# Building the score operands of an attention kernel: split with dimensions on partitions, spread by on-chip DMAs

## What was changed

q and k are projected with weights as the stationary operand, so that dimensions come out on partitions: a group of 128 rows is 16 dimensions x 8 heads, 512 tokens wide, and four groups (q and k, each in two halves of heads) make one stack. GpSimd permutes the columns of the q and k weights once per layer so that rows come out dimension by dimension. Layer 0 projects a second time with weights whose halves of a head are swapped, for the rope. ScalarE and VectorE split a group into three bf16 pieces. SyncE issues 24 DMAs per stack, each copying one piece (128 partitions x 512 bf16) to one slot of 16 partitions x 8 heads. Attention starts when the twelve DMAs of the first eight heads have landed, and waits for the other twelve halfway. The factor 1/4 moves from q to the exponentials. Layer 3's output store moves from SyncE to GpSimd.

```diff
+QSLOTS = [(0, 2, 4), (1, 3), (5,)]
+KSLOTS = [(0, 3, 5), (1, 2), (4,)]
...
+        pieces = sb("pieces", [P, 3, 4, N], BF16)
+        QK = [S[0], S[1], S[2], O]
+        QKR = [T[0], T[1], A[0], A[1]]
+        VB = [T[0], A[0]]
...
+                def stack(b, n, gi, piece):          # SyncE
+                    ready = (high_ready, mid_ready, low_ready)[piece]
+                    sp.wait_ge(ready.handle, ready.at(L, b, 4 * n + gi + 1))
+                    half, k = gi // 2, gi % 2
+                    h0 = H * k + 8 * half
+                    for slot in (KSLOTS if k else QSLOTS)[piece]:
+                        sp.dma_start(qkst[D * slot:D * slot + D, h0:h0 + 8, :], pieces[:, piece, gi, :]).then_inc(stacked[half].handle, 16)
...
+                    for n in range(qkvs[L]):
+                        for i in range(6):
+                            for piece in range(3):
+                                gi = i - piece
+                                if 0 <= gi < 4:
+                                    stack(b, n, gi, piece)
...
-            def stacks(L, b, n):                     # GpSimd, 4 copies per tile
...
+            def permute(L, names):                   # GpSimd, once per layer
+                for name in names:
+                    o, to = WCOLS[L][name], PCOLS[L][name]
+                    step.did(pool.tensor_copy(W[:, to:to + U].rearrange("p (g d h) -> p g d h", d=D, h=8),
+                                              W[:, o:o + U].rearrange("p (g h d) -> p g d h", d=D, h=8)))
+                    if L == 0:
...
-            def stacks(L, b, n):                     # ScalarE, 16 copies per stack
...
+            def qkv(L, b, n):                        # ScalarE
+                if L:
+                    act.wait_ge(biasT_ready.handle, biasT_ready.before(L, 1))
+                for gi in range(5):
+                    if gi < 4:
+                        i = 4 * n + gi
+                        if L:
+                            act.wait_ge(qk_psum.handle, qk_psum.at(L, b, i + 1))
+                            act.activation(pieces[:, 0, gi, :], QK[gi][:, :], ACT.Identity,
+                                           bias=biasT[:, bias_at(n, gi)]).then_inc(high_ready.handle, 1)
+                        else:
+                            act.wait_ge(roped.handle, roped.at(L, b, i + 1))
+                            act.activation(pieces[:, 0, gi, :], left[:, gi, :], ACT.Copy).then_inc(high_ready.handle, 1)
+                    if gi:
+                        i = 4 * n + gi - 1
+                        act.wait_ge(left_ready.handle, left_ready.at(L, b, i + 1))
+                        act.activation(pieces[:, 1, gi - 1, :], left[:, gi - 1, :], ACT.Copy).then_inc(mid_ready.handle, 1)
...
             def qkv(L, b, n, src_kv):                # TensorE
...
+                for gi in range(4):
+                    half, name, src = gi // 2, "qk"[gi % 2] + sfx, src_kv if gi % 2 else xnT
+                    for k in range(KC):
+                        x = mm(QK[gi][:, :], wp(L, name, k, half), src[:, k, :], start=k == 0, stop=k == KC - 1)
+                    x.then_inc(qk_psum.handle, 1)
+                    if L == 0:
                         for k in range(KC):
+                            x = mm(QKR[gi][:, :], wp(L, name + "r", k, half), src[:, k, :], start=k == 0, stop=k == KC - 1)
+                        x.then_inc(turned_psum.handle, 1)
...
+            def half_stacked(L, b, n, half):
+                pe.wait_ge(stacked[half].handle, stacked[half].at(L, b, 12 * n + 12))
...
                 for s in range(-AHEAD, steps + 2):   # soft_attention; the other attentions alike
                     c = s + AHEAD
+                    if c in (0, steps // 2):
+                        half_stacked(L, b, n, c // (steps // 2))
...
             def qkv(L, b, n):                        # VectorE
...
+                def rotate(gi):                      # layer 0 alone
+                    dve.tensor_tensor(left[:, gi, :], QK[gi][:, :], ropeT[:, 0, :], ALU.mult).then_inc(qk_read.handle, 1)
...
+                    dve.tensor_tensor(turned[:, gi % 2, :], QKR[gi][:, :], ropeT[:, 1, :], ALU.mult).then_inc(turned_read.handle, 1)
+                def rotated(gi):                     # layer 0 alone
...
+                    dve.tensor_tensor(left[:, gi, :], left[:, gi, :], turned[:, gi % 2, :], ALU.add).then_inc(roped.handle, 1)
+                def remainder(gi):
...
+                        dve.scalar_tensor_tensor(out=left[:, gi, :], in0=QK[gi][:, :], scalar=biasT[:, bias_at(n, gi)], in1=pieces[:, 0, gi, :],
+                                                 op0=ALU.add, op1=ALU.subtract).then_inc(qk_read.handle, 1)
...
+                def last_piece(gi):
...
+                    dve.tensor_tensor(pieces[:, 2, gi, :], left[:, gi, :], pieces[:, 1, gi, :], ALU.subtract).then_inc(low_ready.handle, 1)
```

More of the change, by code:

```diff
@@ L50 @@
 G = 4
-TLAG = 2
 AHEAD = 5
-EIGHT = [0, 2, 1, 3]
+QSLOTS = [(0, 2, 4), (1, 3), (5,)]
+KSLOTS = [(0, 3, 5), (1, 2), (4,)]
 ROWS = [1, 3]
@@ L63 @@
 WMAX = max(w["end"] for w in WCOLS)
+PCOLS = [dict(q=16 * U, k=17 * U, q2=18 * U, k2=19 * U, qr=20 * U, kr=21 * U, q2r=22 * U, k2r=23 * U), {},
+         dict(q=16 * U, k=17 * U, q2=18 * U, k2=19 * U), dict(q=20 * U, k=21 * U, q2=22 * U, k2=23 * U)]
 EARLY = [8 * U, 8 * U, 3 * U, 8 * U]
@@ L141, in four_layers @@
         qkst = stk[:, :].bitcast(BF16).rearrange("p (h n) -> p h n", h=2 * H)
-        qk_tok = sb("qk_tok", [P, 2, 2 * H, STACK], BF16)
+        pieces = sb("pieces", [P, 3, 4, N], BF16)
         tmp = sb("tmp", [P, 8 * C])
-        qkf = tmp[:, 0:4 * C].rearrange("p (i n) -> p i n", i=2)
-        left = tmp[:, 4 * C:8 * C].rearrange("p (i n) -> p i n", i=2)
+        left = tmp[:, :].rearrange("p (i n) -> p i n", i=4)
+        biasT = sb("biasT", [P, 8])
         rest = tmp[:, 0:8 * C].rearrange("p (a i n) -> p a i n", a=2, i=2)
@@ L157, in four_layers @@
         cnT = probs2[:, :, :]
+        ropeT, turned = probs[:, :, :], probs2[:, :, :]
         pn = sb("pn", [P, 3, N])
@@ L233, in four_layers @@
         xT_act = prog("xT_act", lns, [1] * 4)
[L234 to L242, removed]
+        qk_psum = prog("qk_psum", [8, 0, 8, 8])
+        turned_psum = prog("turned_psum", [8, 0, 0, 0])
+        qk_read = prog("qk_read", [8, 0, 8, 8])
+        turned_read = prog("turned_read", [8, 0, 0, 0])
+        roped = prog("roped", [8, 0, 0, 0])
+        high_ready = prog("high_ready", [4 * n for n in qkvs])
+        left_ready = prog("left_ready", [4 * n for n in qkvs])
+        mid_ready = prog("mid_ready", [4 * n for n in qkvs])
+        low_ready = prog("low_ready", [4 * n for n in qkvs])
+        v_psum = prog("v_psum", [4, NT, 4, 4])
+        v_ready = prog("v_ready", [4, NT, 4, 4])
+        stacked = [prog(f"stacked{i}", [12 * n for n in qkvs], unit=16) for i in range(2)]
+        rope_wide, ropeT_psum, ropeT_ready = sem("rope_wide"), sem("ropeT_psum"), sem("ropeT_ready")
+        permuted = [prog(f"permuted{i}", [0] * 4, [1, 0, 1, 1]) for i in range(2)]
+        bias_wide = prog("bias_wide", [0] * 4, [0, 0, 2, 2])
+        biasT_psum = prog("biasT_psum", [0] * 4, [0, 0, 1, 1])
+        biasT_ready = prog("biasT_ready", [0] * 4, [0, 0, 1, 1])
         scores_ready = prog("scores_ready", other)
@@ L270, in four_layers @@
         ffn_psum = prog("ffn_psum", [NT, 0, NT, NT])
-        ffn_read = prog("ffn_read", [NT, 0, NT, NT])
+        ffn_read = prog("ffn_read", [NT, 0, NT, NT], start=1)
         qk1_psum = prog("qk1_psum", [0, 2 * KC, 0, 0])
@@ L296, in w, with wp @@
             return W[:, o + lo:o + hi]
+        def wp(L, name, k, half):
+            o = PCOLS[L][name] + k * C + half * P
+            return W[:, o:o + P]
         def n_ev(L, variant, j):
@@ L321, in group_end, with bias_at @@
             return G * per * (g + 1) + per
+        def bias_at(n, gi):
+            i = 4 * n + 2 * (gi % 2) + gi // 2
+            return slice(i, i + 1)
         def scale_shift(L, mi, half):
@@ L418, in ln @@
                 pool.tensor_tensor(rstd[:, 1, :], rstd[:, 0, :], mhalf[:, :], ALU.pow).then_inc(rstd_ready.handle, 1)
-            def stacks(L, b, n):
[L422 to L435, removed]
+            def permute(L, names):
[4 more added lines that the diff above has]
+                    if L == 0:
+                        to = PCOLS[L][name + "r"]
+                        hd = D // 2
+                        for d0, d1 in ((0, hd), (hd, 0)):
+                            step.did(pool.tensor_copy(W[:, to:to + U].rearrange("p (g d h) -> p g d h", d=D, h=8)[:, :, d0:d0 + hd, :],
+                                                      W[:, o:o + U].rearrange("p (g h d) -> p g d h", d=D, h=8)[:, :, d1:d1 + hd, :]))
+                step.wait()
@@ L437, in attention, with biases @@
+            def biases(L):
+                pool.wait_ge(loaded.handle, loaded.before(L, 3))
+                for i, name in enumerate(("qkv", "qkv2")):
```

(198 more changed lines are left out.)

9 lines of the change are left out of this document (1 added, 8 removed).

## The program it belongs to

```python
# layer 0, cut; layers 2 and 3 add biases and have no rope
q = rope(h @ w_q);  k = rope(src @ w_k);  v = src @ w_v        # src: h, or the context
scores = einsum('bqhd,bkhd->bhqk', q, k) / sqrt(16)
w = softmax(scores)                                            # layer 3, cross: over the 16 largest
out = einsum('bhqk,bkhd->bqhd', w, v)
...
x = x + out @ w_out;  x = x + ffn(adaln(x))
```

## Where the time went without the edit

| | |
|---|---|
| median of 3 runs | 4129.28 us (4126.77 to 4129.95) |
| the profiled execution | 4122.38 us, span 4120.6 us, granted clock 0.907 |
| TensorE (PE) busy | 3320.5 us, 81% of the span |
| VectorE (DVE) busy | 2531.7 us, 61% |
| ScalarE (ACT) busy | 1717.0 us, 42% |
| GpSimd (POOL) busy | 685.7 us, 17% |
| DMA | 47.66 MB, 2.9% of 16 engines' span in the main queue |
| chain that ended last | PE 54%, DVE 27%, issue 9%, ACT 5% |

### Its profile

One profiled execution on the slowest core, in us unless ns is written; L12 is line 12 of the kernel. 1 busy time (PEld: TensorE's weight loads), 2 busy tenths in 40 slices (PEclk: granted clock), 3 DMA queues, 4 the chain that ended last, 5 costly groups with the idle time before them and its releaser, 6 DMA issues.

```text
span 4120.6 us, 53725 instructions
## 1 busy us (share of the span) xinstructions
PE 3320.5 (81%) x16472; PEld 1735.2 (42%) x16472; DVE 2531.7 (61%) x5579; ACT 1717.0 (42%) x2723; POOL 685.7 (17%) x767
## 2 busy tenths in 40 slices
PE   7888888888899997788787887886787778678677
PEld 4343343433555555334343343363255236325423
DVE  6646666467222223666646666458947966985795
ACT  3434534455111121453435534435634643663462
POOL 2100111011000001011100111014412421441341
PEclk8898888988899998899899898988997999899899
DMA  2000000000200001000000000110000000000000
GB/s 85 6 1 1 6 1 6 1 1 1 99 0 5 5 8 68 1 6 1 6 1 1 6 1 1 54 42 1 1 12 1 1 1 12 1 1 12 1 1 6
DMA packets 13055, 47.66 MB, mean 12 GB/s; under 512 B 1376, under 2 KB 7776, under 8 KB 11104
## 3 DMA queue, kind: packets, MB, share of 16 engines
q1 hardware_dynamic: 12768, 44.10, 2.9%
HBM read 42.00 MB, written 2.10 MB: 11 GB/s over the span
## 4 chain that ended last, share of the span: by engine, by line
PE 54%; DVE 27%; issue 9%; ACT 5%; POOL 1%; DVEq 1%; DMA 1%; ACTq 0%; SPq 0%; POOLq 0%; another core or an unknown queue 0%
DVE nmax L1193 5%; PE A L950 5%; PE T L915 4%; DVE tmp L1230 4%; DVE tmp L1263 4%; PE T L738 3%; DVE top L1258 3%; PE S L764 3%; PE A L678 3%; PE A L908 3%; ACT stk L501 3%; PE O L774 3%; PE A L901 3%; PE A L774 3%; PE A L738 2%
## 5 line engine op out<-in xcount | busy, mean ns | idle before, releaser
L530 ACT ACTIVATE pT<-S 128x512 f32<-128x512 f32 x1024 | 549.8, 601 | 454.2 <-PE S L764 451.6
L501 ACT ACTIVATE stk<-T 96x1024 bf16<-96x1024 bf16 x288 | 276.1, 1034 | 385.2 <-PE T L696 385.2
L1193 DVE TENSOR_REDUCE nmax<-T 128x1 f32<-128x512 f32 x512 | 351.1, 686 | 135.0 <-PE T L738 125.2
L864 PE MATMUL T<-ident,pn 128*128 128x128 f32 x1344 | 232.9, 300 | 199.1 <-ACT pT L346 179.5
L764 PE MATMUL S<-stk 98*128 98x512 bf16 x1024 | 373.4, 390 | 21.0 <-ACT pT L530 20.9
L448 POOL TENSOR_TENSOR pn<-probs 128x512 f32<-128x512 f32 x256 | 324.6, 1268 | 393.0 <-ACT probs L557 393.0
L1193 DVE TENSOR_REDUCE nmax<-A 128x1 f32<-128x512 f32 x512 | 348.5, 681 | 3.9 <-PE A L738 1.5
L416 POOL TENSOR_SCALAR rstd<-mv 128x4 f32<-128x4 f32 x48 | 11.0, 230 | 1976.6 <-DVE mv L1082 1976.6
L696 PE MATMUL T<-identh,qk_tok 128*96 128x128 bf16 x2304 | 180.3, 233 | 130.7 <-ACT stk L501 85.1
L557 ACT ACTIVATE probs<-tmp,nmax 128x512 f32<-128x512 f32 x256 | 184.7, 722 | 231.5 <-DVE tmp L1230 231.5
L864 PEld LDWEIGHTS T<-ident,pn 128*128 128x128 f32 x1344 | 152.5, 148 | 297.0 <-ACT pT L346 265.3
(11 more groups left out here) (200 smaller groups left out, 6110.9 us busy)
## 6 DMA issues: line engine op xcount, KB each, us to landing
W<-in_w SPq DMA_DIRECT2D x4, 2048.0 KB, 12.9
cx<-in_ctxT SPq DMA_DIRECT2D x12, 512.0 KB, 4.2
W<-in_w SPq DMA_DIRECT2D x1, 4358.0 KB, 14.7
W<-in_w SPq DMA_DIRECT2D x1, 3328.0 KB, 16.6
stk<-in_pw SPq DMA_DIRECT2D x2, 1536.0 KB, 6.4
W<-in_w SPq DMA_DIRECT2D x1, 3072.0 KB, 13.6
stk<-in_pw SPq DMA_DIRECT2D x1, 2304.0 KB, 8.8
x_all<-in_x SPq DMA_DIRECT2D x4, 512.0 KB, 14.4
```

The lines of the kernel that those rows point to most:

```text
L501: act.activation(qkst[0:STACK, h:h + 8, t * P:(t + 1) * P], STB[j][0:STACK, :].rearrange("p (h n) -> p h n", h=8), ACT.Copy).then_inc(stac ...
L530: act.activation(hT[:, i % 8, :], S[i % NS][:, :], ACT.Exp).then_inc(exp_ready.handle, 1)
L864: x = pe.transpose(T[j % 2][:, k * P:(k + 1) * P], pn[:, j % 3, k * P:(k + 1) * P], ident[:, :])
L1193: dve.tensor_reduce(nmax[:, m:m + 1], first[i % 2][:, :], AX.X, ALU.max, negate=True).then_inc(max_ready.handle, 1)
```

## Expected

Score stacks, 647 us of 4129 us, were taken to set the end; 8 x 9.5 + 16 x 8.3 = 209 us saved, less some 10 us for weight permutations, gave 3930 us, range 3820 to 4090.

## On the chip

The edit cost 2.3% of the run time.

The changed kernel takes 4223.57 us (4222.77 to 4228.89) beside 4129.61 us for the kernel before: a ratio of 1.0232, 95% interval 1.0214 to 1.0249. It is 94 us slower; 3930 us was forecast.

A forecast was written before the change was run, and what follows sets the result against it.

The forecast's parts named there:

- What the change removes: Score stacks: nothing overlaps and they set the end, 647 of 4129 us; transposes, GpSimd copies and 1 us ScalarE copies go.
- the transfers to the stack: DMAs into a stack before attention starts: 0.8 us each, 13.6 us for 17.
- The rate: Stack DMAs: 0.4 us per 128 KB from loads at 320 KB/us, estimated at 0.8 us for landing in 16 partitions only.
- The count: Stack DMA queue: the first half's twelve DMAs are among the first 17 of 24.
- The lead before the first piece: Start of a stack: 2.2 us before the first piece, with two matmuls of some 0.47 us each per group.
- Issuing: DMA queue of a stack: 0.42 us per issue, 7 us at least for 17, less than moving costs.
- The landing delay: End of a stack's DMAs: 1.6 us, from 6.4 - 1536/320.
- Layer 0: Layer 0 stacks: VectorE's twenty passes, 13.8 us, come first in part; 20 us taken per stack against 29.53 us before.
- The side costs: Weight permutations on GpSimd at the start of layers 0, 2 and 3: a few us each, some 10 us back.
- The rival: Stack DMAs at a quarter of the rate: 1.6 us each, 17 take 27 us, kernel about 4230 us; slower had chance 0.11.

## Afterwards

### Why the prediction was wrong

**What the change removes: right, though not for the reason as worded.** The prediction held that nothing overlaps in a score stack (the operands of the first scores of one attention) and that stacks lie on the path to the end, so that the transposes, GpSimd copies and 1 us ScalarE copies could be saved. Within a stack the engines did overlap: in the first layer 2 stack before, TensorE, VectorE, ScalarE and GpSimd were busy for 21.41 + 16.20 + 14.30 + 11.30 = 63 us in 25.69 us. That a stack as a whole lies on the path held. When the DMAs were made quick and ordered (rows of a stack spread over 96 partitions, the first eight heads' DMAs issued first), the 24 stacks took 325 us less than in the changed kernel (389.7 in place of 714.8 us) and the span was 333 us shorter; the kernel took 3888.88 us, 0.9422 of the time before.

**The main cause of the slowdown: the transfers to the stack, one behind the other at 1.08 us each, with 20 of them ahead of the first scores.** The prediction put 0.8 us on each of 17. That term, 13.6 us per stack, measures 20 x 1.08 = 21.6 us. With the other terms of the forecast as they stood (2.2 us before the first piece, 1.6 us of landing delay) it makes a stack of 25.4 us, as long as the chain that it replaced (25.3 us on average in layers 2 and 3); the lead and the landing delay, both below, make most of the rest up to the 28.6 us measured. TensorE waits 376 us on these DMAs in all. Of the 101 us by which the span grew the 24 stacks make 69 us (714.8 in place of 645.3 us); the time outside them makes the other 32 us. Two things failed in the term:

- *The rate.* The prediction had 0.4 us per 128 KB from loads into 128 partitions and doubled it as a guess for transfers into 16. The trace after shows 115 to 123 GB/s, and landings 1.08 us apart. The cause is which partitions: with the same DMAs written to every sixth partition in place of 16 neighbours, landings came every 0.65 us, as fast as SyncE issued them, and the kernel took 3999.82 us in place of 4223.57 us. The Trainium skill (SBUF — State Buffer, Door 1: The DMA port swizzle) ties the rate to the ports that the partitions reach, by its table four of 16 for 16 neighbours and 13 or 14 for every sixth row; the trace agrees in direction. Its 104 GB/s, for 1 MiB to partitions 0 to 15, is somewhat below the rate measured here (131072 bytes in 1.08 us, 121 GB/s). That ports and not neighbourhood as such are the reason was not tried apart.
- *The count.* The first scores need the twelve DMAs of the first eight heads, and the prediction read them as among the first 17 of 24 in the order of issue. It is 20: eight DMAs of the last eight heads go ahead of the first heads' last one (the low piece of k). With the twelve that are needed issued first, and the rate unchanged, the kernel took 4020.87 us, 203 us less than the changed kernel; 8 x 1.08 x 24 = 207 us is what eight places in that queue are worth.

**The lead before the first piece: too low.** The prediction allowed 2.2 us; in layers 2 and 3 the first DMA was issued 2.7 us after the projection began in six stacks and 4.3 to 4.5 us in the other ten. The forecast took the eight records of 1.89 us for eight matmuls of the program, but the program has four there: each of its f32 matmuls leaves two records. So one group of two 512-wide matmuls takes 1.88 us, not 0.94 us, and about twice that when TensorE starts at the lower granted clock: in the first layer 2 stack, at a granted clock of 0.50, ScalarE could begin only 3.8 us after the projection.

**Issuing: too low, and harmless.** The 0.42 us per issue, read from a load out of HBM, was 0.60 us, one every 0.65 us. As the transfers took 1.08 us, the issues were not the limit; they became it when the rows were spread.

**The landing delay: too low.** 1.6 us was taken; the first DMA of the first layer 2 stack landed 3.4 us after its issue. If 1.08 us of it is its own transfer, 2.3 us is left.

**Layer 0.** 20 us per stack was forecast and 32.2 us measured, with the same queue as the reason: the splits of layer 0 end about 20 us after the projection begins (58.0 us against 37.65 us in the first stack) and the first scores come 12 us later. With rows spread and the first eight heads' DMAs issued first these stacks took 20.6 us.

**The side costs: too low.** 10 us was forecast for the permutations of the weights. Outside the stacks 31.6 us more pass than before (3506.9 in place of 3475.3 us). Of these, 4.3 us lie ahead of the first stack: GpSimd permutes weights first and begins to clear the rows of `stk` at 27.45 us in place of 23.34 us. The other 27 us come in pieces of -1.3 to 3.3 us and one of 7.6 us (between the last stack of layer 0 and the first of layer 2); what makes them up was not run down. Two parts are seen in the trace: the first projection of a sequence now waits for the last read of the feed-forward's output (5.3 us in nine waits), and VectorE's normalising ahead of layer 2, beside GpSimd's copies of biases and weights, took 4.59 us in place of 1.38 us.

**The rival.** The prediction named the way in which it came out: transfers at a quarter of the rate of wide loads, 1.6 us each, 4230 us. That the time was near (4223.57 us) is in part luck: 1.08 us for each of 20, with a longer lead, adds up to about the same as 1.6 us for each of 17. It got a chance of 0.11 although nothing in the trace before showed a transfer into 16 partitions at any better rate.

### What to carry to other kernels

When on-chip DMAs replace engine copies, count the transfers in the queue up to the last one that the next step needs, and multiply by the time of a single transfer with the same destination partitions; if no such row exists, let that unknown be the range. The order of rows in a contraction is free, so the rows that a DMA writes can be spread over the partitions: here that and issuing the urgent half first turned 1.023 of the time into 0.942. An idle engine in the profile is no gain until the wait that replaced its work is shorter than that work.

### What was not expected of the hardware

- The 24 DMAs of a stack go to six different groups of 16 neighbouring partitions, all in one queue, and still landed one behind the other, 1.08 us apart on average (0.97 to 1.13 us by stack). Spreading the 16 partitions of each DMA halved the time per packet (139 to 67 ns, queue's mean) with the same packets and bytes.
- The landing median went from 7.9 to 2.4 us by that alone, and that of a context load in the same queue from 11.9 us behind the slow stack to 3.6 us.
- While TensorE sat idle for 16 us in the first layer 2 stack its granted clock fell to 0.50 of full speed, the lower of its levels (1.2 GHz), and the first scores took 0.61 us each. It cost little: in layer 2's self-attention the stretch from the first scores to the next stack grew by 0.1 to 0.9 us (93.6 us to 93.7 us for the first sequence). In the kernel before, TensorE fell to the same level there while it computed scores: its granted clock was 0.50 from 1661.6 to 1675.0 us, and a score matmul took 0.39 us at 1661.06 us and 0.61 us from 1661.66 us on. In both kernels a maximum on VectorE takes 0.69 us, longer than a score at the lower level.
